# Two alternating places for x3 in a four-layer graph network, in place of a GpSimd copy

**Trace summary.** How to read it: one execution, slowest core, us unless ns; L and a number is a source line. 1 busy time by engine, 2 the same in 40 slices (tenths; PEclk the granted TensorE clock), 3 DMA queues, 4 the chain that set the end, 5 groups by cost and what they waited for, 6 DMA issues and landing times.

```text
span 1487.9 us, 26738 instructions
## 1 busy us (share of the span) xinstructions
PE 1408.5 (95%) x8768; PEld 1183.8 (80%) x8768; DVE 1103.0 (74%) x3633; ACT 984.1 (66%) x2620; POOL 552.6 (37%) x843
## 2 busy tenths in 40 slices
PE   4658999999999999999999999999999999999985
PEld 4547888888888888888888888888888888877864
DVE  4665787877778787777878777787877778786654
ACT  3464848667684866768486676848667684866643
POOL 2353253433425343342524334252434425342400
PEclk8798999999999999999999999999999999999998
DMA  5101011020101102010110201011020100101000
GB/s 152 29 15 33 11 29 30 1 58 1 48 11 29 30 1 58 1 49 10 29 29 1 58 1 49 10 30 30 1 57 2 49 10 15 30 1 43 1 15 15
DMA packets 41291, 39.86 MB, mean 27 GB/s; under 512 B 3777, under 2 KB 41153, under 8 KB 41153
## 3 DMA queue, kind: packets, MB, share of 16 engines
q1 hardware_dynamic: 41152, 38.16, 10.1%
HBM read 12.98 MB, written 8.39 MB: 14 GB/s over the span
## 4 chain that ended last, share of the span: by engine, by line
PE 68%; POOL 11%; DVE 10%; issue 6%; ACT 3%; DMA 0%; SPq 0%; POOLq 0%; ACTq 0%; DVEq 0%
PE GQ L254 7%; PE GQ L256 6%; PE GQ L255 6%; PE MP L254 5%; PE MP L256 5%; PE MP L255 5%; PE GP L254 4%; PE GP L255 4%; PE GP L256 4%; PE GP L932 4%; PE MP L1031 3%; PE CP L254 2%; PE MP L926 2%; POOL on L439 2%; PE CP L256 2%
## 5 line engine op out<-in xcount | busy, mean ns | idle before, releaser
L427 POOL TENSOR_TENSOR p<-p,prd 128x512 f32<-128x512 f32 x128 | 133.3, 1041 | 419.5 <-DVE prd L797 419.5
L532 ACT ACTIVATE p<-p,pnm 128x128 f32<-128x128 f32 x512 | 198.4, 391 | 27.5 <-DVE pnm L791 27.4
L254 PE MATMUL GQ<-a_lo,w_hi 128*128 128x512 f32 x384 | 157.4, 410 | 0.0
L256 PE MATMUL GQ<-a_hi,w_hi 128*128 128x512 f32 x384 | 151.9, 395 | 0.0
L255 PE MATMUL GQ<-a_hi,w_lo 128*128 128x512 f32 x384 | 151.5, 395 | 0.0
L848 DVE SCALAR_TENSOR_TENSOR rt<-rt,ht 128x512 f32<-128x512 f32 x96 | 64.6, 687 | 76.5 <-ACT rt L577 76.5
L787 DVE CUSTOM_DVE_ANT_0 p<-MP,mask 128x128 f32<-128x128 f32 x512 | 118.0, 285 | 1.1 <-issue 1.1
L434 POOL TENSOR_TENSOR x2b<-ob,x2b 128x512 f32<-128x512 f32 x32 | 41.4, 1293 | 168.9 <-DVE ob L809 168.9
L577 ACT ACTIVATE rt<-GQ,bias_r 128x512 f32<-128x512 f32 x96 | 65.3, 682 | 53.1 <-PE GQ L256 53.1
L594 ACT ACTIVATE hv<-GP,bias_v 128x512 f32<-128x512 f32 x96 | 66.0, 688 | 50.9 <-PE GP L256 50.8
L861 DVE TENSOR_TENSOR hv<-hv,ht 128x512 f32<-128x512 f32 x96 | 74.7, 779 | 32.0 <-ACT hv L594 32.0
(11 more groups left out here) (196 smaller groups left out, 4656.1 us busy)
## 6 DMA issues: line engine op xcount, KB each, us to landing
kd_both<-k_both SPq DMA_DIRECT2D x128, 128.0 KB, 2.6
xin<-in_x SPq DMA_DIRECT2D x16, 512.0 KB, 4.1
out<-hv SPq DMA_DIRECT2D x16, 512.0 KB, 2.9
p<-in_w SPq DMA_DIRECT2D x2, 256.0 KB, 4.6
p<-in_wqkv SPq DMA_DIRECT2D x2, 256.0 KB, 6.2
pt<-in_w SPq DMA_DIRECT2D x2, 256.0 KB, 3.5
hu<-in_w SPq DMA_DIRECT2D x2, 256.0 KB, 4.1
rt<-in_w SPq DMA_DIRECT2D x2, 256.0 KB, 4.7
```

Of the source, the lines that this page charges most:

```text
L254: pe.matmul(dst, lhs[0], rhs[1], start=start, stop=False, skip_group_check=shared)
L256: return pe.matmul(dst, lhs[0], rhs[0], start=False, stop=stop, skip_group_check=shared)
L427: pool.tensor_tensor(p, p, prd[b % 2][:, block_heads(k_)].unsqueeze(2).to_broadcast((128, HB, N)), ALU.mult).then_inc(sc_norm, 1)
L532: last = act.activation(p[:, h_, :], p[:, h_, :], ACT.Exp, bias=pnm[b % 2][:, h_:h_ + 1], scale=SCALE, accum_out=pden[b % 2][:, h_:h_ + 1])
```

**Timings so far.**

- time, median of 3 runs: 1492.06 us (1490.11 to 1493.33)
- the profiled execution: 1489.78 us, span 1487.9 us
- TensorE matmul busy (PE): 1408.5 us, 95%
- VectorE busy (DVE): 1103.0 us, 74%
- ScalarE busy (ACT): 984.1 us, 66%
- GpSimd busy (POOL): 552.6 us, 37%
- copy of x3 on GpSimd (L446): 16 times, 30.3 us, idle before it 145.9 us
- bias add into x1 on GpSimd (L409): 16 times, 38.8 us

**Reference program.**

```python
x = _layernorm(x + _L0_gnn_ref(x, adj, ...), axis=-1)   # einsum with adj, times weight, plus bias
x = _layernorm(x + _L1_gnn_ref(x, ..., adj), axis=-1)   # graph attention, softmax, elu
x = _layernorm(x + _L2_gnn_ref(x, ..., adj), axis=-1)   # 8-head masked attention, o + ln(o)
x = _layernorm(x + _L3_gnn_ref(x, adj, adj, ...), axis=-1)

# L3: a gated unit, T = 3 steps, which starts from h = x
for _ in range(T):
    a_in = jnp.einsum('nm,bmd->bnd', in_mat, h)
    a_out = jnp.einsum('nm,bmd->bnd', out_mat, h)
    av = jnp.concatenate([a_in, a_out], axis=-1)
    z = jax.nn.sigmoid(_lin(av, w3_w, w3_b) + _lin(h, u3_w, u3_b))
    r = jax.nn.sigmoid(_lin(av, w4_w, w4_b) + _lin(h, u3_w, u3_b))
    hv = jnp.tanh(_lin(av, w5_w, w5_b) + _lin(r * h, u5_w, u5_b))
    h = (1.0 - z) * h + z * hv
```

**Modification.** x3 becomes two buffers; group g uses x3[g % 2] for writing, for the transposes and the product with adj, and for the last residual. The copy, its buffer, its entry on GpSimd's list and its semaphore are gone. The normalisation that writes x3 now waits only for the residual of the group two before, in place of waits for the copy, the transposes and the product of the group before. The lists of the other engines are the same.

```diff
-    m_rstd.1+2 m_gamma.0+2 c_rstd.2+3 m_gamma.1+2 m_rstd.2+2 c_rstd.3+3 m_rstd.3+2 m_keep+2
+    m_rstd.1+2 m_gamma.0+2 c_rstd.2+3 m_gamma.1+2 m_rstd.2+2 c_rstd.3+3 m_rstd.3+2
...
-        x3 = sb("x3", [128, G, D])
-        x3_kept = sb("x3_kept", [128, G, D])
+        x3 = [sb(f"x3_{i}", [128, G, D]) for i in range(2)]
...
-            def keep_x3(g):
-                pool.wait_ge(m_done, 2 * g + 2)
-                if later(g):
-                    pool.wait_ge(res_done, g)
-                pool.tensor_tensor(x3_kept[:, :, :], x3[:, :, :], one[:, :].unsqueeze(2).to_broadcast((128, G, D)),
-                                   ALU.mult).then_inc(x3_copied, 1)
...
             def x3_norm(g, i):
                 dve.wait_ge(m_rstd, 4 * g + 2 + i + 1)
-                if later(g):
-
-                    dve.wait_ge(x3_copied, g)
-                    dve.wait_ge(x3t_mm, g)
-                    dve.wait_ge(a_mm, step(g - 1, KB))
+                if g > 1:
+                    dve.wait_ge(res_done, g - 1)
                 for b in (2 * i, 2 * i + 1):
-                    last = dve.tensor_scalar(x3[:, b, :], on[:, b, :], m_ln[3][:, b:b + 1], m_ln[5][:, b:b + 1],
+                    last = dve.tensor_scalar(x3[g % 2][:, b, :], on[:, b, :], m_ln[3][:, b:b + 1], m_ln[5][:, b:b + 1],
...
             def res_sum_part(g):
                 dve.wait_ge(hn_mm, step(g, KB * T))
-                dve.wait_ge(x3_copied, g + 1)
                 for k_ in range(KB):
-                    last = dve.tensor_tensor(by_feat(res)[:, k_, :, :], feat(GQ)[:, k_, :, :], by_feat(x3_kept)[:, k_, :, :], ALU.add)
+                    last = dve.tensor_tensor(by_feat(res)[:, k_, :, :], feat(GQ)[:, k_, :, :], by_feat(x3[g % 2])[:, k_, :, :], ALU.add)
...
-                    last = turn_nodes(MP, x3, k_)
+                    last = turn_nodes(MP, x3[g % 2], k_)
...
-                times_adj(GP, x3 if n < KB else hn, k_).then_inc(a_mm, 1)
+                times_adj(GP, x3[g % 2] if n < KB else hn, k_).then_inc(a_mm, 1)
```

More of the change, by code:

```diff
@@ L213, in gnn_stack @@
         x2b_done = sem("x2b_done")
-        x3_copied, x3t_mm, ht0_set, h0_hi, h0_lo = sem("x3_copied"), sem("x3t_mm"), sem("ht0_set"), sem("h0_hi"), sem("h0_lo")
+        x3t_mm, ht0_set, h0_hi, h0_lo = sem("x3t_mm"), sem("ht0_set"), sem("h0_hi"), sem("h0_lo")
         a_mm, a_hi, a_lo = sem("a_mm"), sem("a_hi"), sem("a_lo")
@@ L440, in times_gamma @@
                                    ALU.mult).then_inc(on_scaled, 1)
-            def keep_x3(g):
-                pool.wait_ge(m_done, 2 * g + 2)
-                if later(g):
-                    pool.wait_ge(res_done, g)
-                pool.tensor_tensor(x3_kept[:, :, :], x3[:, :, :], one[:, :].unsqueeze(2).to_broadcast((128, G, D)),
-                                   ALU.mult).then_inc(x3_copied, 1)
             run(POOL_ORDER, {"c_xb": xb, "c_rstd": c_rstd_part, "c_enorm": e_norm_part, "m_x2b": x2b_part, "m_pnorm": p_norm,
-                             "m_rstd": m_rstd_part, "m_residual": residual, "m_gamma": times_gamma, "m_keep": keep_x3,
+                             "m_rstd": m_rstd_part, "m_residual": residual, "m_gamma": times_gamma,
                              "g_rstd": g_rstd_part}, {"c_xb": zeros})
```

**After the run.** Run time went up by 2.2%.

The changed kernel takes 1524.63 us (median of 4 runs, 1524.15 to 1524.83) against 1492.37 us for the kernel before in the same comparison: a ratio of 1.0218, 95% interval 1.020 to 1.0236. That is 32 us slower, outside the predicted range, on the side that was forecast.

A forecast was written before the change was run, and what follows sets the result against it. The prediction took TensorE, busy 95% of the span and fed by a dense VectorE chain, as the bound. It added 12 x 0.45 = 5.4 us to 1492.06 us and gave 1497.0 us, range 1491.0 to 1501.0.

The forecast's parts named there:

- the removed copy gives nothing back: GpSimd: the 1.90 us copy, after 9.88 us idle, is off the TensorE path, so removing it gains nothing directly.
- the two waits taken from the x3 normalisation are worth under 1 us: VectorE ahead of x3: both removed waits had long been met, so they count under 1 us in all.
- the copy had kept the next entry of GpSimd's list back: GpSimd: without the copy, the 2.41 us bias add into x1 starts at about 810.9 instead of 822.6, after the last rstd part.
- Which VectorE operation the add meets: VectorE: the early add, from 810.9 to 813.3, runs beside the difference hv-ht, 0.68 us at 812.16.
- What a collision costs: VectorE: a fully covered hv-ht is slowed by GpSimd and loses 0.2 to 0.59 us; 0.45 used in the sum.
- How many times: The add comes early beside a running gate stage in about 12 of the 16 groups.
- TensorE has no slack behind VectorE here: After hv-ht, an unbroken VectorE sequence ends with c_lo, for which TensorE's weight load waits 0.16 us: no slack.
- The sum: Whole kernel: 12 x 0.45 = 5.4 us lost on 1492.06 us; predicted 1497.0 us.

**Why the forecast was right in direction and far too small.**

The kernel became slower because GpSimd's bias add into x1 (2.36 us, 128x1024) now starts 0.08 us before the second pair of x3 normalisations on VectorE, which is kept out until that add ends. The pair takes 2.75 us in place of 0.74, TensorE stands still for x3 in the meantime, and this happens in 14 of the 16 groups: 14 x 2.01 = 28 us of the measured 32 us. In the profiled execution, the span of which grew by 34.9 us, 4 of these rounds lost 5.9 us more in all: in them TensorE's granted clock fell behind the stall. Putting only the add's old wait back, with both places for x3 kept, took the time to 1491.94 us against 1489.45 us for the kernel before on that chip; moving only the add in GpSimd's list of the old kernel, with its copy kept, gave 1519.64 us. These two runs show the cause from both sides.

- **That the removed copy gives nothing back: right.** It was argued from GpSimd's 9.88 us of idle time ahead of the copy and from its result not being waited for. With the copy gone and the add held, the kernel was no faster than before (ratio 1.0024).
- **That the two waits taken from the x3 normalisation are worth under 1 us: not contradicted.** The same run shows no gain from them.
- **That the copy had kept the next entry of GpSimd's list back, and that this entry would start right behind the last rstd part (GpSimd's last factor for the x3 normalisation): right.** It starts at 826.87 us where that part started at 826.72 us.
- **Which VectorE operation the add meets: wrong, and this is the step that failed first.** The forecast charged only the difference hv-ht of the gated unit, 1.3 us later. But the x3 normalisation waits for the same rstd part that releases the add, so both start together, and it is the operation that TensorE waits for at once. In the changed kernel the normalisations took 2.75 us and hv-ht kept its 0.67 us, since the add was over.
- **What a collision costs: mis-sized, and this is the larger failure.** The forecast took 0.2 to 0.59 us, and 0.45 in its sum, from operations that had met a short GpSimd instruction, or the tail of one, and read it as a slowdown in proportion. Its own row fits another reading: the GpSimd multiply ended at 806.20 us, and r_lo, the subtraction with two SBUF inputs beside it, at 806.75, 0.55 us later, most of the 0.68 to 0.73 us that such a subtraction takes by itself. With the add moved behind the normalisation, so that it met hv-ht after all, that operation took 2.57 us instead of 0.68 in 13 groups, and the kernel took 1515.8 us, 26 us more than the kernel before on that chip, where the forecast had 5.4 us for this very operation. The cost is close to what remains of the GpSimd instruction: 1.89 us here, where 2.01 us of the add remained. With the add cut in four pieces the pair of normalisations took 1.54 us and the kernel 1507.21 us.
- **How many times: 12 forecast, 14 measured.** The bias adds of groups 2 to 15 each meet a normalisation, which needs no running gate stage.
- **That TensorE has no slack behind VectorE here: right, and it went further.** Its wait for x3 rose from 17.5 to 46.6 us in total; with the add moved behind the normalisation, its wait for the result of the gated unit's step rose from 6.5 to 25.6 us. In addition its busy time rose by 7.5 us in the changed kernel: in 4 rounds the granted clock fell behind the stall, an idle stretch of 2.28 us in three of them and of 2.70 in one. In one of them it was 0.77, 0.50 and 0.88 in three stretches of 2 us each (0.50 is 1.2 GHz), and the round took 90.70 us instead of 88.83.
- **The sum:** 1492.06 + 5.4 is 1497.5 us, and the forecast gave 1497.0; against a miss of 28 us the slip is of no weight.

The page "SBUF — State Buffer" of the Trainium skill, section "Who interferes with whom", says that VectorE's second port pair into SBUF is the one GpSimd uses, that whichever of the two issues first holds it for a whole instruction while the other fully blocks, and that a VectorE instruction with two SBUF inputs contends with a GpSimd instruction that reads SBUF. The runs agree: 2.75 us behind an add of 2.36 us, 1.54 us behind pieces, and 2.57 us for hv-ht with two SBUF inputs, while the subtraction c_lo, with one input in PSUM, kept 0.69 us. With the add in pieces hv-ht once started 0.02 us ahead of a piece: it kept its 0.68 us, and the piece took 1.24 us instead of 0.78.

The normalisation is a `tensor_scalar` with only one tensor input. The page "VectorE: DVE Perf Modes" of the Trainium skill, section "Mode 2×_2P — use both read ports for one tensor", says that a float32 `tensor_scalar` from SBUF to SBUF reads through both ports to double its rate. The trace before agrees: by such an instruction 128x512 took 427 ns, where hv-ht, a `tensor_tensor` of the same shape, had a median of 684 ns. The line is the VectorE group by lines of the kernel before (mean ns after the busy us):

```profile
L757 DVE TENSOR_SCALAR mn<-hs 128x512 f32<-128x512 f32 x32 | 13.7, 427 | 1.1
```

For the normalisation itself this is not shown: it has 128x256 elements, half as many, and takes 414 ns (mean), nearly the same, so its length doesn't tell whether it runs at the doubled rate. What the runs show of it is that it was kept out until the GpSimd instruction ended.

**What to carry to other kernels.**

An operation off the critical path can be holding the next one on its in-order engine away from a bad moment. Before it is taken out, ask when its successor will start, which event releases it, and what else that event releases. If a GpSimd add and a VectorE instruction on the critical path are released by the same event, and the latter is of a form that was held here (a `tensor_scalar` from SBUF to SBUF, or two inputs in SBUF), price the collision at close to the full length of the GpSimd instruction (2.01 of 2.36 us here), then put the GpSimd work behind a wait that clears the sensitive stretch; cutting it in four pieces recovered only part of the loss (1507.21 us, against 1491.94 with the wait).

**What was unexpected of the hardware.**

- An ordinary median and a large maximum of one line, 684 and 1275 ns for hv-ht before, marked a wait for the other engine and not a slower rate. The timeline of the kernel before has both sides:

```profile
411.78 1.04 POOL L427 TENSOR_TENSOR p<-p,prd 128x512 f32<-128x512 f32 x1 [0.78 <-DVE prd L797]
412.09 1.27 DVE L861 TENSOR_TENSOR hv<-hv,ht 128x512 f32<-128x512 f32 x1 [0.40 <-ACT hv L594]
```

  GpSimd ends at 412.82 us, and hv-ht at 413.36, 0.54 us later, close to its own 0.68. With the add moved onto it, a GpSimd instruction of 2.36 us, it rose to 2.57 us and ended 0.56 us behind the add. Read in this way, the old trace had the true price.
- The blocked time is shown as VectorE's busy time, not as a wait: the pair of normalisations has a length of 2.75 us and its idle time is 1.31 us, little changed. A search among the waits for GpSimd doesn't find it; a mean or a maximum per line does.
- VectorE gets in between two GpSimd instructions that are issued back to back: with the add in four pieces of together 3.41 us, two normalisations were done after 1.54 us.
- An idle stretch of 2.28 us on TensorE (2.70 in one round) was followed by a fall of the granted clock in 4 rounds and not in others of the same kernel (1.00 throughout behind the same idle stretch in the round at 1007.64 us). In the old kernel with only the order changed the stall was 2.19 us and cost nothing more than itself in nearly all rounds (about 88.77 us each, 1.98 us above the 86.79 us before). What decides between the two stays open.
